# Feed-forward: shared tiles first, combine weights spread by DMA and multiplied on GpSimd, tails packed, way down five units behind; layer norm by pairs

## What was changed

The two units of the shared expert and its two tails are computed first, then the 22 weighted ones. A tail's 48 columns of both up weights lie in one tile, at partitions 0 and 64, so that one product of four matmuls gives both; its high and low part lie in one tile too, so that one pass multiplies both by the down weights. The 0/1 matrix and its matmuls are gone: the combine weights are transposed (two transposes for eight), copied to a DRAM scratch, and read back with one row repeated over each expert's partitions, into 22 tiles in SBUF; GpSimd multiplies the gated product by them, where VectorE did. The first five units have banks of their own; the way down runs five units behind the way up. The two token halves accumulate in two pairs of banks. Layer norm, its transposes and splits go by pairs of 128-token blocks, normalised on VectorE alone; x is loaded and stored in four pieces. The weights that are needed first are loaded on a second queue, and GpSimd casts both halves of the second up weight.

```diff
+        hT_tail = sb("hT_tail", [P, 2, BANK], F32R)
+        cw_rows = sb("cw_rows", [P, 2, P])
+        cw_spread = nc.dram_tensor("cw_spread", (P, 2 * P), F32).ap()
...
-        A_BANKS, B_BANKS, G_BANK, ACC_BANK = (0, 1, 6), (2, 3, 7), 4, 6
+        G_BANK, CW_BANK, ACC_BANK = 4, 6, (4, 6)
+        XT_BANK = ((4, 5), (6, 7), (2, 3), (6, 7), (0, 1), (2, 3))
...
+        UNITS = 2 * (2 + SHARED)
+        LAST_UP = UNITS - 1
+
+        def unit(u):
+
+            if u < 2:
+                return u, SHARED
+            if u < 4:
+                return u - 2, TAIL
+            return (u - 4) // SHARED, (u - 4) % SHARED
+
+        def is_tail(u):
+            return 2 <= u < 4
+
+        def plain(u):
+
+            return u if u < 2 else u - 2
+
+        PLAIN = UNITS - 2
+        WEIGHTED = 2 * SHARED
...
+            def spread_weights(f):
+
+
+                sp.wait_ge(s_cwT, f + 1)
+                sp.dma_start(cw_spread, cwT).then_inc(s_cwd, 16)
+                sp.wait_ge(s_cwd, 16 * (f + 1))
+                rows = cw_spread.rearrange("(q e) (n t) -> e n q t", q=4, n=2)
+                for half in range(2):
+                    for jt in range(SHARED):
+                        parts_ = expert_parts(jt)
+                        need(sp, s_cw[jt], 16 * len(parts_) * (2 * f + half))
+                        for p0, p1, e in parts_:
+                            src = rows[e, half, :, :].unsqueeze(0).to_broadcast([p1 - p0, 4, P])
+                            dst = cwS[SHARED * half + jt][p0:p1, :].rearrange("p (q t) -> p q t", q=4)
+                            sp.dma_start(dst.bitcast(F32), src).then_inc(s_cw[jt], 16)
...
+            def weigh(f, u):
+
+                w, (half, jt) = u - 4, unit(u)
+                pool.wait_ge(s_m, UNITS * f + u + 1)
+                pool.wait_ge(s_cw[jt], 16 * len(expert_parts(jt)) * (2 * f + half + 1))
+                if w >= 2:
+                    pool.wait_ge(s_hlo, UNITS * f + u - 1)
+                pool.tensor_tensor(ff_h[w % 2], cwS[w].bitcast(F32), ff_m[u % MRING], ALU.mult)\
+                    .then_inc(s_h, 1)
...
+            def normalise(group):
+
+                dve.wait_ge(s_rstd, group + 1)
+                for tb in group_blocks(group):
+                    last = dve.scalar_tensor_tensor(xn[group // 2][:, tb % HB, :], x[:, tb, :], mv[:, tb, 0:1],
+                                                    rstd[:, tb:tb + 1].to_broadcast([P, C]), ALU.subtract, ALU.mult)
                 last.then_inc(s_xn, 1)
...
-                def combine_lo():
-
-                    for half in range(2):
-                        dve.wait_ge(s_cwhi, 2 * f + half + 1)
-                        low = cwT[32:64, half_columns(half)]
-                        dve.tensor_tensor(low, ps[32:64, G_BANK + half, :], low.bitcast(F32), ALU.subtract)\
-                            .then_inc(s_cwT, 1)
-
-                def weigh(d):
-
-                    g = 2 * JT * f + d
-                    w = weighted_before(f, d)
-                    dve.wait_ge(s_m, g + 1)
-                    dve.wait_ge(s_g, w + 1)
-                    need(dve, s_hlo, g - 1)
-                    dve.tensor_tensor(ff_h[:, w % 2, :], ps[:, G_BANK + w % 2, :], ff_m[:, g % SRING, :], ALU.mult)\
-                        .then_inc(s_h, 1)
...
-                def spread(g, half, jt):
-
-                    first = weighted_before(f, 0)
-                    w = weighted_before(f, g - 2 * JT * f)
-                    if w - first < 2:
-                        pe.wait_ge(s_cwT, 2 * f + w - first + 1)
-                    else:
-                        pe.wait_ge(s_h, w - 1)
-                    pe.matmul(ps[:, G_BANK + w % 2, :], expert_of[:, jt * P:(jt + 1) * P],
-                              cwT[:, half * HT:(half + 1) * HT], start=True, stop=True).then_inc(s_g, 1)
...
+            def product(f, u, bank, weights):
+                half, jt = unit(u)
+                pe.wait_ge(s_xTlo, 2 * HB * f + 2 * (half + 1))
+                for n, (c, part) in enumerate((c, part) for c in range(CC) for part in (xT_hi, xT_lo)):
+                    last = pe.matmul(ps[:, bank, :], weights[:, c, jt * P:(jt + 1) * P],
+                                     part[:, c, half_columns(half)], start=n == 0, stop=n == 3)
+                return last
...
+            def up_first(f, u):
+                if f == 0 and u == 0:
+                    pe.wait_ge(s_cast_sh, 3)
+                    pe.wait_ge(s_zeroed, 4)
+                if f == 0 and u == 4:
+                    pe.wait_ge(s_cast_a, CC)
+                    pe.wait_ge(s_cast_b, CC)
+                if u == 4:
+                    pe.wait_ge(s_rt_dve, RT_DVE * f + 2)
+                if u >= 5:
+                    pe.wait_ge(s_silu, UNITS * f + bank_user(u) + 1)
+                product(f, u, up_banks(u)[0], up_a).then_inc(s_a, 1)
+
+            def up_second(f, u):
+                if u >= 5:
+                    pe.wait_ge(s_m, UNITS * f + bank_user(u) + 1)
+                product(f, u, up_banks(u)[1], up_b).then_inc(s_b, 1)
+
+            def up(f, u):
+                up_first(f, u)
+                if not is_tail(u):
+                    up_second(f, u)
+
+            def combine(f):
+
+                pe.wait_ge(s_rt_dve, RT_DVE * (f + 1))
+                pe.wait_ge(s_m, UNITS * f + 3)
+                for n in range(2):
+                    last = pe.transpose(ps[:, CW_BANK, n * P:(n + 1) * P], cw_rows[:, n, :], ident[:, :])
+                last.then_inc(s_cwtr, 1)
+
+            def back(f, u):
+                half, jt = unit(u)
+                if u == 0:
+                    pe.wait_ge(s_cast_d, 2 * f + 1)
+                    pe.wait_ge(s_m, UNITS * f + 5)
+                if u == 1:
+                    pe.wait_ge(s_m, UNITS * f + 4)
+                    pe.wait_ge(s_cwT, f + 1)
+                if u == 4:
+                    pe.wait_ge(s_cast_d, 2 * f + 2)
+                pe.wait_ge(s_hlo, UNITS * f + u + 1)
+                moving = [(hT_tail[:, half, :])] if is_tail(u) else [t[plain(u) % HRING] for t in (hT_hi, hT_lo)]
+                end = LAST_UP if half else LAST_UP - SHARED
+                for b in range(HB):
+                    for n, part in enumerate(moving):
+
+                        last = pe.matmul(ps[:, ACC_BANK[half] + b // 2, (b % 2) * C:(b % 2 + 1) * C],
+                                         part[:, b * P:(b + 1) * P], down[:, jt, :],
+                                         start=u == half and n == 0 and b % 2 == 0,
+                                         stop=u == end and n == len(moving) - 1, skip_group_check=True)
+                    if b % 2:
+                        last.then_inc(s_down, 1)
+
+            def ffn(f):
+                if f == 0:
+                    transpose_stream(0)
+                    transpose_stream(1)
+                    transpose_stream(2)
+                    logits(0, 0)
+                    transpose_stream(3)
+                    up_first(0, 0)
+                    logits(0, 1)
+                    token_logits(0)
+                    up_second(0, 0)
+                else:
+                    logits(1, 0)
+                    up(1, 0)
+                    transpose_stream(10)
+                    transpose_stream(11)
+                    logits(1, 1)
+                    token_logits(1)
+                for u in range(1, 7):
+                    up(f, u)
+                combine(f)
+                back(f, 0)
+                back(f, 1)
+                up(f, 7)
+                back(f, 2)
+                back(f, 3)
+                up(f, 8)
+                for u in range(9, UNITS):
+                    up(f, u)
+                    back(f, u - 5)
+                back(f, UNITS - 5)
+                back(f, UNITS - 4)
+                if f == 0:
+                    transpose_stream(4)
+                back(f, UNITS - 3)
+                if f == 0:
+                    transpose_stream(5)
+                back(f, UNITS - 2)
+                back(f, UNITS - 1)
```

More of the change, by code:

```diff
@@ L46, in macaron_kernel @@
     JR = INTER * E
-    SHARED = JT - JR // P
+    SHARED = JR // P
+    TAIL = JT - 1
+    assert SHARED == TAIL - 1 and JTAIL <= 48
     HB = TB // 2
@@ L262, in chunk_bank, with up_banks, bank_user, expert_parts @@
             return ps[:, PT_BANK + (FIRST[t] + c) % 2, 0:nb * P].rearrange("p (b k) -> p b k", k=P)
[L266 to L282, removed]
+        UNITS = 2 * (2 + SHARED)
[12 more added lines that the diff above has]
+        WEIGHTED = 2 * SHARED
+        UP_BANKS = ((0, 1), (2, 3), (6, 6), (7, 7), (4, 5))
+        def up_banks(u):
+            return UP_BANKS[u] if u < len(UP_BANKS) else UP_BANKS[(u + 1) % 2]
+        def bank_user(u):
+            return u - 5 if u < 7 else u - 2
+        MRING, HRING, SRING = len(ff_m), len(hT_hi), len(ff_s)
+        def expert_parts(jt):
+            cuts = sorted({0, P, *(e * INTER - jt * P for e in range(E + 1) if 0 < e * INTER - jt * P < P)})
```

(232 more changed lines are left out.)

455 lines of the change are left out of this document (178 added, 277 removed).

## The computation

```python
x = x + 0.5 * ffn(layernorm(x))
x = x + attention(layernorm(x))        # 16 heads of 128, causal, ALiBi
x = x + 0.5 * ffn(layernorm(x))

def ffn(xt):                            # E = 8 experts of 176 columns, K = 2, one shared expert
    scores = sqrt(softplus(xt @ gate_w.T))
    idx = top_k(scores + gate_b, 2)     # cw: the scores of the two, zero elsewhere
    y = sum(expert(xt, w1[e], w2[e], w3[e], cw[:, e]) for e in range(8))
    return y + expert(xt, sw1, sw2, sw3)

def expert(xt, w1, w2, w3, cw=None):
    h = silu(xt @ w1.T) * (xt @ w3.T)
    return (h if cw is None else cw[:, None] * h) @ w2.T
```

## Baseline

| | before |
|---|---|
| median of three runs | 712.29 us |
| the profiled execution | 712.66 us, span 710.9 us |
| TensorE (PE) busy | 668.3 us, 94% |
| VectorE (DVE) busy | 527.9 us, 74% |
| ScalarE (ACT) busy | 452.0 us, 64% |
| GpSimd (POOL) busy | 250.5 us, 35% |
| DMA | 14.21 MB, 11391 packets |

### Its profile

The page is one execution under the profiler, slowest core; times in us unless marked ns, Lnnn a source line. Parts: engine busy times, 40 slices in busy tenths (PEclk is TensorE's granted clock), DMA queues, the critical chain, the costliest instruction groups (busy, mean ns, idle before and its releaser), DMA issues.

```text
span 710.9 us, 12926 instructions
## 1 busy us (share of the span) xinstructions
PE 668.3 (94%) x4142; PEld 612.2 (86%) x4142; DVE 527.9 (74%) x1241; ACT 452.0 (64%) x1024; POOL 250.5 (35%) x155
## 2 busy tenths in 40 slices
PE   3799997699999999999999999999999999699996
PEld 3688887589999999999999999999999988568885
DVE  6866864467787967879677786877879689886675
ACT  6434363587786867868687686877868677443332
POOL 6401002544454444554444445444544430200000
PEclk9999997999999999999999999999999999999999
DMA  6100000000000000000000000000000000100000
GB/s 201 59 1 23 1 1 0 24 22 8 24 9 30 4 28 22 7 22 7 30 22 7 22 7 30 22 7 22 7 7 1 8 1 1 47 0 1 1 30 30
DMA packets 11391, 14.21 MB, mean 20 GB/s; under 512 B 1528, under 2 KB 8792, under 8 KB 11360
## 3 DMA queue, kind: packets, MB, share of 16 engines
q1 hardware_dynamic: 11360, 13.82, 6.2%
HBM read 12.72 MB, written 1.05 MB: 19 GB/s over the span
## 4 chain that ended last, share of the span: by engine, by line
PE 85%; DVE 6%; ACT 4%; issue 2%; POOL 1%; DMA 0%; DVEq 0%; ACTq 0%; POOLq 0%
PE ps L1325 17%; PE ps L1359 14%; PE ps L1305 14%; PE ps L1219 12%; PE ps L1337 8%; PE ps L1267 6%; PE ps L1401 6%; PE ps L1376 4%; PE ps L1198 1%; PE ps L1255 1%; ACT srow L606 1%; DVE pT_lo L934 1%; DVE srow L823 1%; DVE bn L807 1%; POOL qkv L440 1%
## 5 line engine op out<-in xcount | busy, mean ns | idle before, releaser
L998 DVE CUSTOM_DVE_ANT_0 srow<-ps,alibi 128x128 f32<-128x128 f32 (+7 forms) x128 | 96.5, 754 | 54.4 <-issue 54.3
L618 ACT ACTIVATE pT_hi<-ps 128x512 fp32r<-128x512 f32 (+1 forms) x192 | 90.8, 489 | 63.1 <-PE ps L1337 62.7
L434 POOL TENSOR_TENSOR sq<-qkv 128x1024 f32<-128x1024 f32 x32 | 60.6, 1895 | 167.8 <-ACT qkv L613 167.8
L1006 DVE TENSOR_TENSOR pT_lo<-ps,pT_hi 128x512 fp32r<-128x512 f32 (+1 forms) x192 | 105.8, 552 | 8.3 <-ACT pT_hi L618 4.7
L1305 PE MATMUL ps<-kT,qT_hi 128*128 128x512 f32 (+5 forms) x384 | 100.8, 344 | 3.9 <-DVE qT_lo L1019 3.0
L606 ACT ACTIVATE srow<-srow,neg_max 128x128 f32<-128x128 f32 (+7 forms) x128 | 98.1, 768 | 0.0
L1325 PE MATMUL ps<-w_hi,xT_hi 128*128 128x384 f32 x256 | 94.4, 369 | 2.2 <-DVE xT_lo L831 1.4
L613 ACT ACTIVATE qkv<-ps 128x384 f32<-128x384 f32 x128 | 62.0, 486 | 50.7 <-PE ps L1325 49.8
L1337 PE MATMUL ps<-ident,srow 128*128 128x128 f32 x576 | 89.7, 273 | 2.5 <-DVE pT_lo L1006 1.4
L440 POOL TENSOR_TENSOR qkv<-qkv,qk_r 128x1024 f32<-128x1024 f32 x32 | 60.7, 1897 | 79.4 <-ACT qk_r L639 79.4
L1325 PE MATMUL ps<-w_lo,xT_hi 128*128 128x384 f32 x256 | 87.5, 342 | 0.0
(11 more groups left out here) (153 smaller groups left out, 1669.5 us busy)
## 6 DMA issues: line engine op xcount, KB each, us to landing
raw<-w_qkv SPq DMA_DIRECT2D x16, 384.0 KB, 2.9
raw<-w_proj SPq DMA_DIRECT2D x16, 128.0 KB, 2.0
raw<-w_down SPq DMA_DIRECT2D x2, 768.0 KB, 6.6
x<-x_in SPq DMA_DIRECT2D x2, 512.0 KB, 4.1
out<-x SPq DMA_DIRECT2D x2, 512.0 KB, 2.9
srow<-w_up_a SPq DMA_DIRECT2D x1, 792.0 KB, 5.3
alibi<-w_up_b SPq DMA_DIRECT2D x1, 792.0 KB, 6.9
raw<-w_down SPq DMA_DIRECT2D x2, 24.0 KB, 6.8
```

The lines of the kernel that those rows point to most:

```text
L618: act.activation(chunk_part(pT_hi, t, c), chunk_bank(t, c, nb), ACT.Copy).then_inc(s_pthi, 1)
L998: dve.tensor_tensor_reduce(out=srow[:, P * ROW_AT[t]:P * ROW_AT[t] + k], in0=scores[:, score_at(t):score_at(t) + k], in1=alibi[:, par, T - ...
L1006: dve.tensor_tensor(chunk_part(pT_lo, t, c), chunk_bank(t, c, nb), chunk_part(pT_hi, t, c).bitcast(F32), ALU.subtract).then_inc(s_ptlo, 1)
```

## Forecast, written ahead of the run

Both feed-forwards were taken as bound by TensorE once routing is done. From 712.3 us, 17.3 (work removed), 3.6 (banks) and 2 (layer norm, loads, stores) came off and 2 of stall was added: 691.4 us, range 683 to 699 us.

## On the chip

The kernel now needs 1.8% more time.

The changed kernel takes 725.67 us (median of four runs, 722.45 to 726.95) against 712.18 us before, a ratio of 1.0182 (95% interval 1.016 to 1.0204). The forecast was 691 us, 683 to 699 us.

What follows compares the result with a forecast made beforehand.

Steps and rivals of the forecast that it cites:

- the price of a tile: Reads of combine weights: about 2 us per 256 KB tile of short pieces, below the new period of 2.79 us.
- 1 us of stall per feed-forward: Before the first weighted way down: the new weight path's about 8 us, about covered by units in between, plus 1 us.
- The rival: DMA of repeated 512-byte rows needs 4 us per tile, 27 us more per feed-forward, about 745 us; chance of slower 0.05.
- The work taken off TensorE: Both feed-forwards: spreads 5.1 us, packed tails 2.8 us, transposes about 0.8 us; 8.7 us each, 17.3 us for both.
- the extra banks: TensorE during routing: five slots hold one more whole unit; 1.8 us off each feed-forward, 3.6 us in all.
- The layer norm by pairs: Layer norm by pairs, with earlier loads and stores in quarters: 2 us saved in all.
- GpSimd's product: Weighted units: half of a product that takes 1.9 us, about 0.95 us per unit, and stays hidden.

## Review

### Why the prediction was wrong

**The main cause.** The kernel became slower because the 22 tiles of combine weights are read back from DRAM so that up to 128 partitions of one transfer read the same 512-byte pieces. This is slow. A single such tile of 256 KB with the queue empty needs 7.8 us until GpSimd can use it, and the 36 reads that fill the 22 tiles take 58.1 us to issue in the first feed-forward. With the same number and size of pieces, but a different address for each partition (which leaves out the experts' own combine weights), the issues took 22 us, the first tile 3.0 us and the kernel 696.8 us instead of 725.7 us. With the addresses still shared and each partition's weights in one run of 2 KB, the issues took 18 us and the kernel 701.7 us.

**The step that failed: the price of a tile.** I took about 2 us for a tile from transfers of 128 and 384 KB, below TensorE's 2.79 us per unit, and 1 us of stall per feed-forward. Those transfers read every byte once and gave no price for a repeated address. Measured, a tile was issued every 2.6 us (58.1 / 22), and a whole one landed 11 to 12 us after its issue. Both the delay and the pace cost time. In the first feed-forward GpSimd's first product began 12.2 us behind the combine transposes and the first weighted way down 15.0 us behind them (47.81 - 32.78), where I had about 8 us. TensorE had by the start of that product done the up products of ten of the 26 units, and had 16 x 1.84 + 22 x 0.95 = 50.3 us left, 2.3 us per tile; so a pace of 2.6 us, which I would have called enough against 2.79 us, was too slow. From the first weighted way down to attention it took 61.2 us, and 55.6 us when only two tiles were read. With 20 of the 22 tiles not read the kernel took 708.6 us, and with quick reads of all 22 it took 696.8 us: of the 29 us about 12 us belong to the late first tile and 17 us to the pace (708.6 - 696.8 and 725.7 - 708.6, if the two costs simply add). The wait for the first tile also took TensorE's clock: in the changed kernel it waited 4.3 us, and from 47.8 to 51.1 us its granted clock was 0.55 in the mean, so mostly its level of 1.2 GHz, and a matmul of 512 columns took 0.63 us instead of 0.39.

**The rival had the right place.** I named slow reads of repeated 512-byte rows as the way to a slower kernel, at 4 us per tile and 745 us, and put 0.05 on it. The pace was 2.6 us, not 4, and that was enough: the test against 2.79 us left out that TensorE runs ahead while it waits, and that the first tile comes late.

**The work taken off TensorE was sized about rightly.** I put 8.7 us per feed-forward on the spreads, the packed tails and the transposes, and 1.8 us on the extra banks, by which one unit more is done ahead of the combine transposes (48 up matmuls, where it was 40). With quick reads (an address for each partition), combine transposes to attention took 65.7 us instead of 73.3, and combine transposes to the end 66.1 us instead of 76.1: 17.6 us for both. The unit that moved ahead is 3.7 us of it (2 x 1.84), so 13.9 us are left for the work taken off, where I had 17.3 us and 2 us of stall against it. The chain is then 1.84 us of up and 0.95 us of way down in turn, the 2.79 us that I used.

**The layer norm by pairs cost time at the second feed-forward.** I took 1.8 us off each feed-forward for the extra banks and 2 us in all for the pairs and the smaller loads and stores. The start of the first gained in most of the kernels with the change: TensorE got to the combine transposes at 30.1 to 30.7 us in the five profiled experiments, though at 32.8 us in the changed kernel, against 32.7 us before. The start of the second, from the last value matmul to those transposes, grew from 25.5 to 31.6 us. With the reads in runs of 2 KB, putting all four pairs and both logits ahead of the first unit up, and VectorE's additions ahead of three of the normalisations, brought it to 27.3 us and the kernel from 701.7 to 696.5 us. A smaller reordering, on the kernel with slow reads, brought nothing (724.5 us). What makes the 1.8 us that are left was not tried. This is the second step that failed: even with quick reads the kernel took 696.8 us, 5.4 us above the forecast of 691.4, and its start of the second feed-forward was 5.6 us longer than before (31.1 against 25.5).

**GpSimd's product was slower than forecast, and not hidden everywhere.** I put it at 0.95 us, half of one of twice the length, and took it as hidden behind TensorE; it took about 1.3 us. It also slowed VectorE. The groups of the changed kernel's first feed-forward, from 34 to 106 us (busy us, mean ns of one):

```profile
L925 DVE TENSOR_TENSOR qT_lo<-ysq,qT_hi 128x512 fp32r<-128x512 f32 x21 | 19.9, 950 | 24.5 <-ACT qT_hi L605 24.0
...
L465 POOL TENSOR_TENSOR ysq<-pT_hi,srow 128x512 f32<-128x512 f32 x5 | 6.8, 1350 | 32.9 <-DMA pT_hi<-cw_spread 32.7 <-DVE qkv L914 0.2
...
L925 DVE TENSOR_TENSOR qT_lo<-qkv,qT_hi 128x512 fp32r<-128x512 f32 x2 | 1.4, 682 | 0.0
```

The low part of a weighted unit takes 950 ns in the mean; that of the two shared units, done before GpSimd's first product, takes 682 ns. The mean mixes two cases: a low part that began at 46.97 us, after GpSimd's product had ended, took 0.69 us, and one that began at 54.38 us, beside products that ran from 52.39 to 55.07 us, took 1.24 us. The Trainium skill (SBUF — State Buffer, Who interferes with whom) says that a VectorE instruction with two SBUF inputs contends with a GpSimd instruction that reads SBUF; these rows agree. In the second feed-forward of the kernel with runs of 2 KB only the first product (1.30 us) and its low part (1.09 us) are in the chain. Towards the end of its first feed-forward later ones are too, with a low part of 1.72 us at 81.28 us and a product of 1.68 us at 86.73 us, while VectorE also does the layer norm for attention; what that costs was not tried.

### What to carry to other kernels

A read from DRAM in which many partitions take the same short piece has a price of its own (here 2.6 us per tile, against 1.0 us, 22.2 / 22, at addresses of their own), and transfers that read each byte once don't show it: time one tile alone and a row of them before building a pipeline on them, or make each partition's read one long run. For a stream that feeds a bound engine, compare two numbers with what the engine has left to do, the pace and the time to the first tile; a stream that merely keeps the usual pace does not make up for a late start. When a stage is cut into smaller pairs, look at what stands between the pairs in each engine's order.

### What the runs showed of the hardware that was not expected

Reading one 512-byte piece into many partitions at once gave 90 GB/s with the DMA engines busy 44% of the time; the same pieces at addresses of their own gave 228 GB/s, and shared runs of 2 KB gave 241 GB/s. The Trainium skill (DMA: Bandwidth & Descriptors, Specifications) names 512 bytes as the smallest transfer that reaches line rate. The pieces of 512 bytes at addresses of their own came within 6% of the runs of 2 KB, which does not speak against it; the ones with shared addresses show that the size alone did not set the rate here. Where in the memory or the DMA engines the shared piece is held up, and why longer runs escape it, these runs do not show.
